# A four-layer graph network: the first pair of graphs taken through layer 0 ahead of the second, and the odd convolution taps split by weight part

**Trace summary.** One profiled execution on the slowest core, in us unless ns is written; L12 is line 12 of the kernel. 1 busy time (PEld: TensorE's weight loads), 2 busy tenths in 40 slices (PEclk: granted clock), 3 DMA queues, 4 the chain that ended last, 5 costly groups with the idle time before them and its releaser, 6 DMA issues.

```text
span 131.7 us, 2028 instructions; the slowest of 8 cores (128.4 to 131.9 us)
## 1 busy us (share of the span) xinstructions
PE 108.2 (82%) x712; PEld 91.3 (69%) x712; DVE 81.1 (62%) x240; ACT 52.4 (40%) x111; POOL 31.6 (24%) x64
## 2 busy tenths in 40 slices
PE   6949199639595899759979996999799898998990
PEld 6948197338494899658859875978687475796780
DVE  0616804954997779999862967937403375757433
ACT  4020303754926451933447346023248061215630
POOL 8641400350745000464000000605330003014100
PEclk9986869995999599999999999999999999999999
DMA  5899999300000000000000000000000000010102
GB/s 97 204 286 331 316 341 327 148 0 0 5 0 0 0 0 5 2 0 0 0 0 0 5 0 0 5 0 5 0 0 0 0 0 0 5 40 0 40 0 80
DMA packets 2681, 7.38 MB, mean 56 GB/s; under 512 B 432, under 2 KB 1328, under 8 KB 2416
## 3 DMA queue, kind: packets, MB, share of 16 engines
q1 hardware_dynamic: 2672, 7.26, 18.1%
HBM read 6.74 MB, written 0.52 MB: 55 GB/s over the span
## 4 chain that ended last, share of the span: by engine, by line
PE 52%; DVE 26%; ACT 6%; issue 5%; DMA 5%; POOL 2%; SPq 1%; DVEq 0%; ACTq 0%
DMA kst<-in_dram 5%; DVE hb L1064 4%; DVE hb L1059 3%; PE pD L337 2%; PE pB L736 2%; PE pD L339 2%; PE pA L368 2%; PE pB L339 2%; PE pB L338 2%; PE pD L338 2%; PE pB L337 2%; PE pD L402 2%; PE pD L368 2%; DVE xn L1019 2%; PE pB L691 2%
## 5 line engine op out<-in xcount | busy, mean ns | idle before, releaser
L1827 POOL TENSOR_TENSOR ve<-mv,epsln 128x1 f32<-128x1 f32 (+1 forms) x6 | 1.2, 193 | 43.4 <-DVE mv L1013 43.4
L1506 ACT ACTIVATE hsq<-hb 128x512 bf16<-128x512 f32 x8 | 5.0, 628 | 8.8 <-DVE hb L1059 8.5
L1008 DVE BATCH_NORM_STATS2 st<-x_all 128x6 f32<-128x128 f32 x20 | 4.6, 279 | 3.1 <-DMA x_all<-in_dram 3.0
L352 PE MATMUL pB<-ones 128*128 128x128 f32 x28 | 5.4, 381 | 1.0 <-DVE ones L934 1.0
L337 PE MATMUL pB<-y_hi,c_hi 128*128 128x256 f32 (+1 forms) x17 | 5.3, 309 | 0.9 <-ACT odd_s L1545 0.9
L352 PEld LDWEIGHTS pB<-ones 128*128 128x128 f32 x28 | 5.2, 293 | 1.0 <-DVE ones L934 1.0
L337 PE MATMUL pD<-y_hi,c_hi 128*128 128x256 f32 (+1 forms) x17 | 5.5, 324 | 0.0
L1064 DVE TENSOR_SCALAR hb<-hb,srs 128x512 f32<-128x512 f32 x8 | 5.4, 740 | 0.0
L1059 DVE TENSOR_TENSOR hb<-pA,in_s 128x512 f32<-128x512 f32 x4 | 2.6, 686 | 4.5 <-PE pA L339 4.5
L393 PE MATMUL pA<-kst,hb 128*128 128x128 f32 x16 | 3.0, 336 | 2.8 <-DVE hb L1064 2.8
L393 PEld LDWEIGHTS pA<-kst,hb 128*128 128x128 f32 x16 | 2.6, 184 | 3.8 <-issue 3.6
(11 more groups left out here) (393 smaller groups left out, 349.1 us busy)
## 6 DMA issues: line engine op xcount, KB each, us to landing
tail_s<-in_dram SPq DMA_DIRECT2D x1, 1280.0 KB, 18.2
raw_c<-in_dram SPq DMA_DIRECT2D x1, 1088.0 KB, 12.2
adjT_all<-in_dram SPq DMA_DIRECT2D x2, 512.0 KB, 7.6
prep_s<-in_dram SPq DMA_DIRECT2D x1, 740.5 KB, 15.0
gate_s<-in_dram SPq DMA_DIRECT2D x1, 576.0 KB, 13.0
x_all<-in_dram SPq DMA_DIRECT2D x2, 256.0 KB, 5.6
in_s<-in_dram SPq DMA_DIRECT2D x1, 512.0 KB, 7.4
out_dram<-x_all SPq DMA_DIRECT2D x4, 128.0 KB, 1.7
```

The costliest lines, as they stand in the source:

```text
L352: mm(o[:, 0:P], ones[:], ones[:], start=True, stop=True)
L1008: i = v.bn_stats(ln_st[k][0:n, q, :], tile)
L1506: s(hsq[:], hb[p][:, q, :], ACT.Square, accum_out=ssq[p][:, q:q + 1]).then_inc(done["hsq"], 1)
```

**Timings so far.**

| what | before |
|---|---|
| median of 3 runs | 134.31 us (133.24 to 136.05) |
| profiled execution, its own time | 133.96 us |
| its span on the slowest core | 131.9 us |
| spans of the 8 cores | 128.4 to 131.9 us |
| TensorE busy | 108.2 us (82%) |
| VectorE busy | 81.1 us (62%) |
| ScalarE busy | 52.4 us (40%) |
| GpSimd busy | 31.6 us (24%) |
| mean granted TensorE clock of the slowest core | 0.948 |
| chain that ended last, by engine | PE 52%, DVE 26%, ACT 6%, issue 5%, DMA 5%, POOL 2% |

**Computes.**

```python
h = relu(layernorm(x)); x = x + L0(h, adj)
h = relu(layernorm(x)); x = x + L1(h, adj)
h = relu(layernorm(x)); x = x + L2(h, adj)
h = relu(layernorm(x)); x = x + L3(h, adj)

# L0: neighbour sum, 128 -> 512, RMS norm, SiLU, 512 -> 128
agg = eps * h + adj @ h
u = rmsnorm(agg @ W1 + b1) * w
out = silu(u) @ W2 + b2

# L1: two convolutions over the nodes (1 tap, 17 taps), a message branch, a GRU cell
c = relu(bn1(conv1(h)));  c = relu(bn2(conv2(c)) + h)
s = h @ w_se.T + b_se;    A = exp(-squared_distances(s)) * adj
nmp = A @ relu(h @ w_msg.T + b_msg)
gi = concat(c, nmp) @ w_ih.T + b_ih;  gh = h @ w_hh.T + b_hh
out = gru(gi, gh, h)
# L2: five small graph convolutions on joints 0..24; L3: attention masked by adj
```

**Modification.** TensorE's order: pair 0 goes through `hidden0` before pair 1 is aggregated. The transposes, the SiLU, the W2 product, the residual and the transposes of the next layer are done by halves of a pair (two row tiles), and pair 0's steps alternate with pair 1's `hidden0`. Pair 0 gets banks of its own (`bank_hid`, `bank_tr`, `bank_out`) out of those that lay unused in this layer. Of pair 0's odd taps, the 16 matmuls with the high part of the weights come first; the 8 with the low part come after pair 1's last W2 product. The low parts of the even taps' and summed taps' weights are made by GpSimd instead of VectorE. Pair 1's first norm is applied by ScalarE in one step (scale and bias), with the bias from GpSimd. Pair 1's message result (`nmp`) is used in a high and a low part, as pair 0's is, in place of one float32 product for each of three gates.

```diff
...
+        pool_step, shift1, conv2_lo_pool = sem("pool_step"), sem("norm1_shift"), sem("conv2_low_by_pool")
+
+        def bank_agg(p):
+
+            return pD[0] if p else pA[0]
+
+        def bank_hid(p, q):
+
+            return pD[1 - q % 2] if p else (pA[1], pB[0], pB[1], pC)[q]
+
+        def bank_tr(p, half, k):
+
+            return pA[k] if p else ((pB[2], pA[0]), (pA[1], pB[0]))[half][k]
+
+        def bank_out(p, half):
+
+            return pD[half] if p else (pB[1], pB[2])[half]
 
...
                         pe.wait_ge(done["agg_lo"], p + 1)
-                    if q >= 2:
+                    if p and q >= 2:
                         pe.wait_ge(done["hb"], Q * p + q - 1)
                     t = slice(q * P, q * P + P)
-                    three(bank0(p)[1 - q % 2][:], ag_hi[p][:, t], ag_lo[p][:, t], w1_hi[:], w1_lo[:], True, True
+                    three(bank_hid(p, q)[:], ag_hi[p][:, t], ag_lo[p][:, t], w1_hi[:], w1_lo[:], True, True
                           ).then_inc(done["w1_mm"], 1)
...
-            def hidden0_transposes(p, *chunks):
-                for c in chunks:
-                    if c == 0:
-                        at_first(pe, p, consts_loaded, 16)
-                        pe.wait_ge(done["hb"], Q * (p + 1))
-                        pe.wait_ge(done["u0"], 2 * (p + 1))
-                    if c >= 2:
-                        pe.wait_ge(done["sT"], C0 * p + c - 1)
-                    for q in range(Q):
-                        i = nc.tensor.transpose(bank0(p)[1 - c % 2][:, q * P:q * P + P], hb[p][:, q, c * P:c * P + P], ident)
-                    i.then_inc(done["u_tr"], 1)
-
-            def output0(p, *tiles):
-                for q in tiles:
-                    if q == 0:
-                        at_first(pe, p, layer0_loaded, 16)
-                        pe.wait_ge(done["sT"], C0 * (p + 1))
+            def hidden0_transposes(p, half, k):
+
+                pe.wait_ge(done["u0"], 2 * p + half + 1)
+                if p:
+                    pe.wait_ge(done["sT"], 2 * C0 if half == 0 else 2 * C0 + 2 * (k + 1))
+                for c in (2 * k, 2 * k + 1):
+                    for t in range(2):
+                        i = nc.tensor.transpose(bank_tr(p, half, k)[:, ((c % 2) * 2 + t) * P:((c % 2) * 2 + t + 1) * P],
+                                                hb[p][:, 2 * half + t, c * P:c * P + P], ident)
+                i.then_inc(done["u_tr"], 1)
+
+            def output0(p, half):
+                at_first(pe, p, layer0_loaded, 16)
+                pe.wait_ge(done["hb"], Q * (p + 1))
+                pe.wait_ge(done["sT"], 2 * C0 * p + C0 * (half + 1))
+                for t in range(2):
                     for c in range(C0):
-                        i = mm(bank0(p)[1][:, q * D:q * D + D], hb[p][:, q, c * P:c * P + P], w2_s[:, c, :],
+                        i = mm(bank_out(p, half)[:, t * D:t * D + D], hb[p][:, 2 * half + t, c * P:c * P + P], w2_s[:, c, :],
                                start=(c == 0), stop=(c == C0 - 1))
-                if q == Q - 1:
-                    i.then_inc(done["w2_mm"], 1)
-
-
-            def h2_transposes(p):
-                pe.wait_ge(done["xn2"], 2 * (p + 1))
-                for q in range(Q):
+                i.then_inc(done["w2_mm"], 1)
+
+
+            def h2_transposes(p, half):
+                pe.wait_ge(done["xn2"], 2 * p + half + 1)
+                for q in (2 * half, 2 * half + 1):
                     i = nc.tensor.transpose(bankB(p)[1][:, q * P:q * P + P], xn2[:, q * P:q * P + P], ident)
-                i.then_inc(done["h2_tr"], 1)
+                if half:
+                    i.then_inc(done["h2_tr"], 1)
 
             def project_dist(p):
...
+            def first_odd_high(*taps):
+
+                for j in taps:
+                    if j == 1:
+                        pe.wait_ge(conv2_hi, 1)
+                        pe.wait_ge(done["y1_lo"], 1)
+                    w = slice((2 * j - 1) * D, 2 * j * D)
+                    mm(odd_o(0), c2_hi[:, w], y1_hi[:, 1, :, j - 1:j - 1 + ODD_N], start=(j == 1), stop=False)
+                    mm(odd_o(0), c2_hi[:, w], y1_lo[:, 1, :, j - 1:j - 1 + ODD_N], start=False, stop=False)
+
+            def first_odd_low(*taps):
+
+                for j in taps:
+                    if j == 1:
+                        pe.wait_ge(conv2_lo, 1)
+                    w = slice((2 * j - 1) * D, 2 * j * D)
+                    i = mm(odd_o(0), c2_lo[:, w], y1_hi[:, 1, :, j - 1:j - 1 + ODD_N], start=False, stop=(j == E_TAPS - 1))
+                i.then_inc(done["odd_mm"], 1)
+
             def conv2_even(p, *taps):
 
                 for j in taps:
...
                 for j in taps:
                     if j == 0:
-                        at_first(pe, p, conv2_lo, 2)
+                        at_first(pe, p, conv2_lo_pool, 2)
                         pe.wait_ge(done["xs_lo"], p + 1)
...
-            def of_nmp(o, j, start, stop):
+            def of_nmp(o, j, start, last):
                 w = slice(j * D, j * D + D)
-                return three(o, ih_hi[:, 1, w], ih_lo[:, 1, w], nm_hi[:], nm_lo[:], start, stop)
+                for n, (w_of, m_of) in enumerate(((ih_hi, nm_hi), (ih_hi, nm_lo), (ih_lo, nm_hi))):
+                    mm(o, w_of[:, 1, w], m_of[:], start=start and n == 0, stop=last and n == 2, skip_group_check=last)
...
             def nmp(p, o, j, start):
                 pe.wait_ge(done["nm_hi"], p + 1)
-                if p:
-                    mm(o, gate_s_ih[:, 1, j * D:(j + 1) * D], nm_f, start=start, stop=True, skip_group_check=True)
-                else:
-                    pe.wait_ge(done["nm_lo"], p + 1)
-                    of_nmp(o, j, start, False)
+                pe.wait_ge(done["nm_lo"], p + 1)
+                of_nmp(o, j, start, p == 1)
...
             warm_up(pB[2], 14)
             aggregate(0)
-            aggregate(1)
             hidden0(0, 0)
             hidden0(0, 1)
             hidden0(0, 2)
             hidden0(0, 3)
+            aggregate(1)
+            hidden0_transposes(0, 0, 0)
+            hidden0_transposes(0, 0, 1)
+            hidden0_transposes(0, 1, 0)
+            hidden0_transposes(0, 1, 1)
             hidden0(1, 0)
+            output0(0, 0)
             hidden0(1, 1)
-            hidden0_transposes(0, 0)
+            output0(0, 1)
             hidden0(1, 2)
-            hidden0_transposes(0, 1)
+            h2_transposes(0, 0)
             hidden0(1, 3)
-            hidden0_transposes(0, 2)
-            hidden0_transposes(0, 3)
-            output0(0, 0)
-            output0(0, 1)
-            output0(0, 2)
-            output0(0, 3)
-            hidden0_transposes(1, 0)
-            hidden0_transposes(1, 1)
-            hidden0_transposes(1, 2)
-            hidden0_transposes(1, 3)
             constants3()
-            h2_transposes(0)
+            hidden0_transposes(1, 0, 0)
+            hidden0_transposes(1, 0, 1)
+            h2_transposes(0, 1)
+            project_conv(0)
+            project_dist(0)
             output0(1, 0)
+            hidden0_transposes(1, 1, 0)
+            hidden0_transposes(1, 1, 1)
+            first_odd_high(1, 2, 3, 4, 5, 6, 7, 8)
             output0(1, 1)
-            project_conv(0)
-            output0(1, 2)
-            project_dist(0)
-            output0(1, 3)
-            conv2_odd(0, 1)
-            conv2_odd(0, 2)
-            conv2_odd(0, 3)
-            conv2_odd(0, 4)
-            conv2_odd(0, 5)
-            conv2_odd(0, 6)
-            conv2_odd(0, 7)
-            conv2_odd(0, 8)
+            first_odd_low(1, 2, 3, 4, 5, 6, 7, 8)
             project_msg(0)
             conv2_even(0, 0)
             distances(0, 0)
             conv2_even(0, 5)
             conv2_even(0, 6)
             messages(0, 0)
+            h2_transposes(1, 0)
+            h2_transposes(1, 1)
             conv2_even(0, 7)
-            h2_transposes(1)
...
             def conv2_low():
+
                 dve.wait_ge(conv2_hi, 1)
-                v.tensor_tensor(c2_lo[:], raw_c2, c2_hi[:].bitcast(F32), ALU.subtract).then_inc(conv2_lo, 1)
-
-            def conv2_sums_low():
-                dve.wait_ge(conv2_hi, 2)
-                v.tensor_tensor(cs_lo[:], raw_cs, cs_hi[:].bitcast(F32), ALU.subtract).then_inc(conv2_lo, 1)
+                v.tensor_tensor(odd_taps(c2_lo[:]), odd_taps(raw_c2), odd_taps(c2_hi[:]).bitcast(F32), ALU.subtract
+                                ).then_inc(conv2_lo, 1)
...
             def norm1_center(p):
                 dve.wait_ge(done["mean1"], p + 1)
-                before(dve, "h1", p, 2)
                 for q in range(Q):
                     i = v.tensor_scalar(xc1[:, q * P:q * P + P], x_tile(p, q), ln_mv["1"][:, q, 0:1], 0.0, ALU.subtract, ALU.max)
...
             def x_bias(p):
                 at_first(dve, p, layer0_loaded, 16)
-                dve.wait_ge(done["xc1"], p + 1)
+                if p:
+                    dve.wait_ge(done["h1"], 4)
+                else:
```

(193 more changed lines are left out.)

**Effect.** Run time went up by 2.1%.

The changed kernel takes 136.66 us (median of 4 runs, 135.89 to 136.98); the kernel before, run beside it, takes 134.95 us (133.24 to 136.05). The ratio is 1.021, with a 95% interval of 1.011 to 1.031. Beside the later runs the kernel before averaged 135.4 and 134.7 us, against which 136.5 us is 0.8% and 1.4% more: that the change costs time is clear, how much is known to about 1%. The range of the prediction ended at 134.2 us.

What follows compares the result with a forecast made beforehand. Up to about 60 us the prediction took a relay between engines as the bound, TensorE nearly dense after; even taps near 52 instead of 55.57 us gave 134.3 - 3.5 = 130.8 us, range 127.5 to 134.2.

Steps and rivals of the forecast that it cites:

- The early start: Pair 0's projection near 14.9 us, 5.4 us earlier, filling TensorE's 3.2 us wait; hidden transposes near 21 to 22 us.
- The stops behind it: New TensorE waits of 1 to 2.5 us expected near 30 to 45 us, as VectorE and ScalarE alternate between pairs.
- The sum: 134.3 - 3.5 = 130.8 us, with the even taps starting near 52 us instead of 55.57.
- two handovers: Pair 0's second norm roots behind pair 1's on GpSimd, and pair 1's scaling behind pair 0's norm; no separate sizes.
- The strongest way to a slower kernel: GpSimd's two more passes slow scaling: two 2.1 us losses, 1 to 3 us waiting, about 137.5 us; slower 0.11.
- VectorE's relief: VectorE gives up about 2.4 us of low parts, which GpSimd takes.
- The gates' split products: Pair 1's split products for the gates, expected to change little.

**Why the prediction was wrong.**

**The measured outcome and its main cause.** The prediction said 130.8 us, 3.5 us faster; the kernel took 136.66 us, a ratio of 1.021. The main cause is the place of two entries in the engines' fixed orders, behind pair 0's W2 product (the product with W2, 512 to 128 columns). Pair 0's second norm had its mean at 30.9 us, but its root on GpSimd stood behind pair 1's RMS root and started at 33.3; its normalised second half was ready at 36.0 us, but its transposes on TensorE stood behind pair 1's hidden transposes and ran at 41.0. With these two entries moved and nothing else, the changed kernel took 0.975 of the time of the kernel before instead of 1.021 (132.0 us on average instead of 136.5); one of them alone gave 1.006 (GpSimd), the other 0.993 (TensorE). A second cause, a pass on GpSimd that slows VectorE, is worth 2.4%.

**The early start: right, but for one wait.** The prediction said that pair 0's projection would start near 14.9 us and its hidden transposes near 21 to 22; they started at 14.17 and 21.26 us, the latter 7.4 us earlier than before. (The terms it gives, 28.6 less 5.4 less 0.8 us, make 22.4, so the closer figure has no working behind it.) It also said that TensorE's wait of 3.2 us for pair 1's first norm would be filled. That wait went, but one of 3.1 us, for the low part of pair 0's aggregate, stood ahead of the projection in its place. Up to 30 us TensorE's waits fell only from 9.3 to 7.3 us (medians of the cores).

**The stops behind it: seen, and mis-sized; this is the step that failed.** The sum let about half of the lead of 7 us go, and kept 3.5 us at the even taps of pair 0's second convolution, the last stage before the two kernels run alike. It named two handovers (pair 0's roots on GpSimd behind pair 1's, pair 1's scaling on VectorE behind pair 0's norm) and expected new TensorE waits of 1 to 2.5 us between 30 and 45 us; it did not name the transposes of pair 0's second half behind pair 1's on TensorE, the entry that cost most. There were four waits, of 2.1, 1.7, 2.1 and 1.2 us on the slowest core, 7.1 to 7.4 us between 30 and 50 us on every core, where the kernel before had 3.5 to 4.1. So the whole lead was lost and 3.0 us more: the even taps came at 57.4 us against 54.4 (medians of the cores), and not 3.5 us earlier. Over the whole way to the even taps TensorE's waits rose from 13.8 to 15.2 us, which is 1.4 of the 3.0 us; the rest is its own work taking longer, much of it at half clock. What the sum left out is that a pair worked in halves passes an in-order engine twice as often, and each passing can stand behind the other pair.

**The clock: not in the sum, and not the difference.** The forecast has no term for TensorE's clock. TensorE was granted only 0.55 to 0.73 from 33 to 52 us, against 0.82 to 1.00 before. With idle matmuls in its stops all cores of the changed kernel were granted 1.00 there and the even taps started at 53.7 us instead of 57.4. But the kernel before, treated the same way, gained 3.5 us there and took 0.968 of its time, while the filled changed kernel took 0.983 of that same time. The forecast was made by taking 3.5 us from the times of the kernel before, so the clock's cost there was already in it. At held clock the change still costs 2.8 us at the even taps and about 1.5% in all. The Trainium skill's page "TensorE: Matmul & The Clock Gate", in the section on the clock gate, says that the throttled state is the default and that activity releases it; the traces agree, with 0.50 granted from 35 to 50 us on the slowest core, behind a stop of 2.1 us and with three more stops in it, and 1.00 once the stops were filled.

**GpSimd: the right danger, at the wrong place.** The strongest way to a slower kernel was said to be GpSimd's passes slowing VectorE's scaling (3.78 us against 1.67 for four tiles), through two new passes near pair 1's second norm. In the trace those ran while VectorE scaled nothing: pair 1's two scalings took 0.88 and 0.87 us. As the prediction feared, they did hold up the root of pair 1's second norm (mean ready at 53.5 us, root begun at 57.2 behind the last pass), but TensorE shows no wait for that norm. It was the old pass, the sum of the convolution weights, that did harm: the change moved it from 35.4 to 21.4 us, onto the scaling of pair 0's second half, which took 2.96 us instead of 0.88. Before, the same collision of 2.1 us lay hidden, since TensorE was busy with pair 0's W2 product until about 39 us and pair 1's transposes followed at 38.90. Now TensorE stopped 2.15 us for it. With the sum held back until the scaling was done, the kernel took 0.996 of the time before instead of 1.021. The 137.5 us given for this case were nearly met, but by other causes, and they do not follow from their own terms: two losses of 2.1 us and 1 to 3 us more make 139.5 to 141.5 us on 134.3, and 136 to 138 us only if the lead of 3.5 us is kept, which the case says is spent.

**VectorE's relief: right, and worth nothing.** It gave up about 2.4 us of low parts and took on a low part for pair 1's message result (busy 81.2 us before, 79.2 after). It was not what TensorE waited for as a busy engine: from 33 to 52 us it was busy 10.0 to 11.7 of 19 us on the eight cores, against 14.9 to 17.1 before. The gates' split products moved nothing that could be seen on the slowest cores, where both kernels take 76.4 us or 0.1 less from the even taps to the end; on four other cores of the changed kernel this was 0.7 to 0.9 us more, and why was not looked for. What the split of the odd taps and the move of pair 1's first norm to ScalarE are worth by themselves was not measured, nor what is left of the loss with the two entries moved and the pass held back together.

**What to carry to other kernels.**

When work is split in halves to run ahead, read for each in-order engine what stands before each half, and when that predecessor's data comes: here two entries that were ready 2.4 and 5 us before they ran cost more than the head start brought, and moving them took no extra work. A pass that collides with another engine's is priced by what waits behind it at its new time, not by what it cost at its old one. Test a clock theory on both kernels: here both gained alike from a held clock, and only the same treatment of the kernel before showed that the clock wasn't the difference.

**What the runs showed that was not expected.**

Idle matmuls in the stops made both kernels faster: 0.968 of the time for the kernel before with 36 of them, 0.983 for the changed one with 47 (3.7% below the 1.021 it has without), although TensorE's own work was the same.

GpSimd's pass over two float32 operands held up some VectorE instructions and not others. In the run with the sum held back, while GpSimd worked from 23.4 to 25.8 us, the subtraction from PSUM took 0.69 us as always (0.68 in the changed kernel outside such a pass), but the cast of 128 columns took 0.82 us instead of 0.21; and in the changed kernel the first of the two tiles that took 2.96 us lasted until 23.9 us, just behind the end of GpSimd's pass at 23.7, and the second took 0.48 us. The Trainium skill's "GPSIMD Engine Reference", in its key points, says that GpSimd shares its SBUF interfaces with VectorE and contends with VectorE instructions in a two-port mode or with two SBUF inputs; the trace agrees for the subtraction, which has only one input in SBUF and was not held up. The cast and the scaling have one SBUF tensor as input too and were held up, so by that sentence they would have run in a two-port mode, which no run here shows.
